# Seven early loads made four, and two of them issued from ScalarE's queue

## The chip, the cores and the metric

The kernel runs on the 8 cores of one Trainium2 chip. Each core computes 2 of the 16 batch entries, with no traffic between cores. The metric is the device time in microseconds of the slowest core.

## What is computed

A decoder layer of three sublayers, each followed by a residual sum and a layer norm. The change touches what feeds the first one, an autocorrelation over the feature axis (512 long):

```python
f = jnp.fft.rfft(xh, axis=-1)
corr = jnp.fft.irfft(f * jnp.conj(f), n=L, axis=-1)
weights, delay = jax.lax.top_k(corr, top_k)          # top_k = 6
tmp_corr = jax.nn.softmax(weights, axis=-1)
# x rolled by each delay, weighted and summed
x = _layernorm(x + _L0_attn_ref(x), axis=-1)
x = _layernorm(x + _L0_xattn_ref(x, ctx_4096, Wq, Wk, Wv, Wo), axis=-1)   # keys and values from context and x
x = _layernorm(x + _L0_ffn_ref(x, ...), axis=-1)     # low-rank corrected feed-forward
```

## The kernel before

A core holds its 128 rows (2 x 64) turned, as four chunks of 128 features by 128 rows (XT, CTX). Everything stays in on-chip memory; weights come in once. Each engine has its own instruction list, written out by hand, and the lists are tied by semaphores: `loaded[...]` for transfers (16 when one has landed), others by name. There is no scheduler: the order in the text is the order on the engine.

The Fourier transforms are matmuls with DFT matrices. The forward ones are in FT: slots 0 and 1 for even frequencies, 4 and 5 for odd ones, both loaded; slots 2, 3 and 6 are made from them by ScalarE with alternated or turned sign (L555, L557). The inverse ones are in IT. CONSTS holds the odd cosines for the inverse of the correlation, columns for the variance, and a few scalars. EYE is the unit matrix, used to transpose. WKV holds the key and value weights.

The start of the program, in the order of its dependences:

- TensorE (PE) begins with 7 matmuls on zeros, `keep_busy`, L273.
- VectorE (DVE) folds x into sums and differences (FOLD, L776 and L777) once xT has landed. PE multiplies FOLD by the even matrices (`even_spectrum`, L228, 8 passes) and the odd ones (`odd_spectrum`, L233 to L236). Half the even matmuls wait for the sign-turned slots.
- ScalarE (ACT) squares the spectra, PE turns them into the correlation (L285 to L291; L290 and L291 read CONSTS), and DVE finds the 6 largest lags and builds a row of weights WF, in two halves (L786 to L801).
- Meanwhile PE runs 3 more `keep_busy` matmuls and then 9 of the 12 chunks of the context's keys, `context_keys(range(0, 9))`, L258, from CTX and the key weights. They stand in PE's list ahead of the transposes of WF (`turn_pair`, L241), so the transposes wait for both WF and these 9 chunks.
- After the transposes come the spectrum of the weights (L228 to L236 again, on WT), the product of spectra on DVE (L811, L814), the inverse transform (L313 to L318) and the layer norm's scale. Then queries, keys, values, attention, the output projection and the feed-forward follow, nearly all bound by PE or DVE.
- GpSimd (POOL) rounds low-rank weights when their load `b13` has landed (L711), then the value weights (L716), then takes the root for the first layer norm (L708).

All loads are issued by SyncE (SP) at L189, in this order: xT, even matrices, odd matrices, CONSTS, CTX, EYE, key weights, inverse matrices, `wq0`, value weights, `b13`, the rest. An operation of float32 on PE is two passes, so 9 chunks show as 18.

Of the kernel before, what the change touches and what calls it, by code (L numbers as in the profile page):

```python
# [42 lines left out]
def dft_tables():  # L43

    g = np.arange(P)
    j = np.arange(P)
    alt = (-1.0) ** g
    even = 2 * np.pi * np.outer(j, 2 * g) / D  # L50
# [18 lines left out]
    consts = np.concatenate([co.T * 2.0 / D, np.zeros((P, 1)), power, np.full((P, 1), -0.5), low, alt[:, None]], 1)  # L69
    return tuple(a.astype(np.float32) for a in (fwd_even, fwd_odd, inverse, consts, np.eye(P)))  # L70


def decoder_layer(nc, xT, ctxT, wkT, wvT, wqT, woT, w13, w2T, a13, b13, a2, fwd_even, fwd_odd, inverse, consts, eye, out):
    ctx = ExitStack()
    with ctx:
# [28 lines left out]
        XT, ROWSB, CTX = sb("XT", [KD, ROWS]), sb("ROWSB", [D]), sb("CTX", [KD, ROWS])  # L104
        IT, CONSTS, EYE, CI = sb("IT", [6, P]), sb("CONSTS", [LAGS + 7]), sb("EYE", [P])[:], sb("CI", [LAGS])
# [46 lines left out]
        names = ["xT", "ctx", "fwd_even", "fwd_odd", "inverse", "consts", "eye", "wk", "wv", "bs"]  # L152
# [34 lines left out]
        def _(sp):  # L187
# [33 lines left out]
        def _(pe):  # L221
            def even_spectrum(dst, src, done):

                for im in range(2):
# [63 lines left out]
            pe.wait_ge(loaded["consts"], 16)  # L288
# [9 lines left out]
            pe.wait_ge(loaded["eye"], 16)  # L298
# [246 lines left out]
        def _(act):  # L545
# [66 lines left out]
            act.activation(X1H[:], X1N[:], ACT.Copy).then_inc(x1_hi, 1)  # L612
            act.activation(CTXH[:], CTX[:], ACT.Copy).then_inc(ctx_hi, 1)
# [77 lines left out]
        def _(pool):  # L691
# [26 lines left out]
            pool.wait_ge(loaded["consts"], 16)  # L718
# [4 lines left out]
            pool.tensor_tensor(X1L[:], X1N[:], X1H[:].bitcast(F32), ALU.subtract).then_inc(x1_lo, 1)  # L723
            pool.wait_ge(ctx_hi, 1)
            pool.tensor_tensor(CTXL[:], CTX[:], CTXH[:].bitcast(F32), ALU.subtract).then_inc(ctx_lo, 1)
# [17 lines left out]
        def _(dve):  # L743
# [34 lines left out]
            dve.wait_ge(loaded["fwd_even"], 16)  # L778
# [176 lines left out]
def _kernel_inputs(inp):  # L955
# [41 lines left out]
ORDER = ["xT", "ctxT", "wkT", "wvT", "wqT", "woT", "w13", "w2T", "a13", "b13", "a2", "fwd_even", "fwd_odd", "inverse", "consts", "eye"]  # L997
# [13 lines left out]
```

## Time and profile before

| | us |
|---|---|
| runs | 81.68 and 81.36, median 81.52 |
| the profiled execution | 81.46 |
| its span on the slowest core (5) | 79.7 |
| spans of cores 0, 1, 5 | 79.4, 79.6, 79.7 |
| spans of cores 2, 3, 6, 7 | 78.0, 78.0, 78.1, 78.0 |
| span of core 4 | 76.9 |

The span runs from a core's first instruction to its last; the profiled execution's own time is 1.76 us longer (81.46 less 79.7). On core 5, PE is busy 69.2 us (87% of the span), DVE 42.9, ACT 39.9 and POOL 34.4. The engines' shares say little here, since the change is all in the first 15 us. The rows to read are those of single cores: eight cores run the same program, and they differ only by when their transfers land and what clock their TensorE is granted.

### The profile page before, as it was taken

What the parts mean: (1) busy time and instruction counts of PE and PEld (TensorE: products, weight loads), DVE (VectorE), ACT (ScalarE), POOL (GpSimd) and SP (SyncE); (2) the same over time, 40 slices, a digit from 0 to 9 for tenths busy, and PEclk for the clock granted to TensorE, in tenths of its full rate; (3) what the DMA queues carried; (4) which work ended last, traced back from release to release, by engine and by line L of the source; (5) the groups of instructions that cost most, each with busy time, mean ns of one, the idle gap of its engine ahead of it and who ended that gap; (6) DMA issues with size and microseconds to landing.
All of it is one profiled execution on the core that took longest, in us unless ns stands there. A gap on an engine that the chain in (4) does not pass through costs nothing.

```text
span 79.7 us, 1324 instructions; the slowest of 8 cores (76.9 to 79.7 us)
## 1 busy us (share of the span) xinstructions
PE 69.2 (87%) x469; PEld 60.3 (76%) x469; DVE 42.9 (54%) x113; ACT 39.9 (50%) x107; POOL 34.4 (43%) x29
## 2 busy tenths in 40 slices
PE   4999429998899999999998999999999999999500
PEld 1388029797798989999987968988986899996300
DVE  1040892056305803423407997999978753796550
ACT  6137282103129479999849679995001435431000
POOL 6800200032549983949800972999960030400020
PEclk9999995699999999999999999999999999999985
DMA  1889899999999999999989600000000000000003
GB/s 6 256 87 247 268 366 281 285 290 327 336 333 357 339 364 316 248 234 343 335 299 328 271 15 0 0 0 0 0 8 0 0 0 0 0 0 8 0 0 132
DMA packets 3858, 13.31 MB, mean 167 GB/s; under 512 B 908, under 2 KB 1932, under 8 KB 3596
## 3 DMA queue, kind: packets, MB, share of 16 engines
q1 hardware_dynamic: 3708, 13.09, 53.8%
q10 hardware_dynamic: 144, 0.13, 0.5%
q8 instruction: 4, 0.07, 0.3%
q14 instruction: 2, 0.02, 0.1%
HBM read 12.83 MB, written 0.26 MB: 164 GB/s over the span
## 4 chain that ended last, share of the span: by engine, by line
PE 46%; DVE 18%; issue 14%; DMA 10%; SPq 3%; ACT 3%; POOL 1%; POOLq 1%; DVEq 1%
PE bank L250 14%; DMA WKV<-in_wkT 10%; PE bank L347 5%; PE bank L258 5%; DVE OTL L880 4%; PE bank L475 3%; SPq L189 3%; DVE PT L855 2%; DVE OTH L871 2%; DVE OTL L878 2%; PE bank L273 2%; PE bank L267 2%; PE bank L265 2%; PE bank L266 2%; PE bank L370 2%
## 5 line engine op out<-in xcount | busy, mean ns | idle before, releaser
L729 POOL TENSOR_TENSOR WOL<-WO,WOH 128x1536 fp32r<-128x1536 f32 x4 | 13.9, 3478 | 9.5 <-ACT WOH L619 9.5
L250 PE MATMUL bank<-XT,WQ 128*128 128x128 f32 x72 | 8.5, 275 | 0.0
L250 PEld LDWEIGHTS bank<-XT,WQ 128*128 128x128 f32 x72 | 8.3, 192 | 0.0
L708 POOL TENSOR_TENSOR RSTD<-vh,CONSTS 128x1 f32<-128x1 f32 x3 | 1.7, 557 | 13.9 <-DVE vh L765 11.8
L258 PE MATMUL bank<-CTX,WKV 128*128 128x128 f32 x24 | 4.5, 354 | 2.6 <-DMA WKV<-in_wkT 2.6
L273 PE MATMUL bank<-BUSY 128*128 128x512 bf16 x17 | 5.7, 483 | 1.2 <-DVE BUSY L772 1.2
L258 PEld LDWEIGHTS bank<-CTX,WKV 128*128 128x128 f32 x24 | 4.1, 259 | 3.1 <-issue 3.1
L370 PE MATMUL bank<-WOH,OTH 128*128 128x256 f32 x24 | 6.3, 298 | 0.0
L732 POOL TENSOR_TENSOR W13L<-W,WKVR 128x688 fp32r<-128x688 f32 (+1 forms) x2 | 6.3, 3149 | 0.0
L619 ACT ACTIVATE WOH<-WO 128x1536 fp32r<-128x1536 f32 x4 | 5.9, 1484 | 0.1
L370 PE MATMUL bank<-WOL,OTH 128*128 128x256 f32 x24 | 5.8, 280 | 0.0
L637 ACT ACTIVATE bank<-bank,nb 128x128 f32<-128x128 f32 x16 | 5.4, 339 | 0.7 <-DVE nb L840 0.6
L370 PE MATMUL bank<-WOH,OTL 128*128 128x256 f32 x24 | 5.4, 285 | 0.1
L347 PE MATMUL bank<-KC,QC 96*128 96x128 f32 x32 | 4.4, 282 | 0.6 <-ACT QC L629 0.4
L347 PEld LDWEIGHTS bank<-KC,QC 96*128 96x128 f32 x32 | 3.9, 191 | 1.2 <-issue 1.2
L840 DVE TENSOR_REDUCE nb<-bank 128x4 f32<-128x512 f32 x4 | 2.8, 691 | 3.6 <-PE bank L347 3.6
L370 PEld LDWEIGHTS bank<-WOH,OTH 128*128 128x128 f32 x24 | 4.2, 188 | 0.3 <-issue 0.3
L273 PEld LDWEIGHTS bank<-BUSY 128*128 128x128 bf16 x17 | 1.8, 115 | 3.3 <-issue 1.4
L370 PEld LDWEIGHTS bank<-WOL,OTH 128*128 128x128 f32 x24 | 4.2, 188 | 0.0
L365 PE MATMUL bank<-PT,VB 128*96 128x256 f32 x16 | 4.2, 384 | 0.0
L370 PEld LDWEIGHTS bank<-WOH,OTL 128*128 128x128 f32 x24 | 3.9, 188 | 0.3 <-DVE OTL L880 0.3
L671 ACT ACTIVATE XN<-ROWSB,m 128x512 f32<-128x512 f32 x1 | 0.7, 722 | 6.5 <-DVE m L911 6.5
(194 smaller groups left out, 171.7 us busy)
## 6 DMA issues: line engine op xcount, KB each, us to landing
WQ<-in_wqT SPq DMA_DIRECT2D x4, 768.0 KB, 13.4
WO<-in_woT SPq DMA_DIRECT2D x4, 768.0 KB, 20.3
W<-in_w SPq DMA_DIRECT2D x1, 1376.0 KB, 10.8
A<-in_a SPq DMA_DIRECT2D x1, 1376.0 KB, 9.2
WKV<-in_wkT SPq DMA_DIRECT2D x1, 768.0 KB, 7.7
WKV<-in_wvT SPq DMA_DIRECT2D x1, 768.0 KB, 11.9
W<-in_w2T SPq DMA_DIRECT2D x1, 768.0 KB, 12.3
XT<-in_xT SPq DMA_DIRECT2D x1, 256.0 KB, 3.1
```

What stands on the lines that cost most here:

```text
L250: ins = pe.matmul(dst[:, m * P:(m + 1) * P], wts[:, k, m * P:(m + 1) * P], act[:, k, :], start=i == 0, stop=i == KD - 1)
L258: ins = pe.matmul(kproj[:, m * P:(m + 1) * P], WK[:, j, m * P:(m + 1) * P], CTX[:, j, :], start=j == 0, stop=j == KD - 1)
L273: pe.matmul(dst[:], BUSY[:, 0:P], BUSY[:], start=True, stop=True)
L347: ins = pe.matmul(s_b[v % 2][:, u * P:(u + 1) * P], q, KC[0:HD, v, 2 * b:2 * b + 2].rearrange("p a b -> p (a b)"), start=True, stop=True)
L365: ins = pe.matmul(pv_b[v][0:HD, b * 2 * P:(b + 1) * 2 * P], VB[:, b, v * HD:(v + 1) * HD], PT[:, v % 2, 2 * b:2 * b + 2, :].rearrange("p a ...
L370: return pe.matmul(wo_acc[n][:, 0:HALF], heads[:, v % 2, m, :], wts[:, v, m, n * HALF:(n + 1) * HALF], start=start, stop=stop)
L619: act.activation(WOH[:, v], WO[:, v], ACT.Copy).then_inc(wo_hi, 1)
L637: ins = act.activation(s_b[v % 2][:, u * P:(u + 1) * P], s_b[v % 2][:, u * P:(u + 1) * P], ACT.Exp, bias=nb[:, v % 2, u:u + 1], accum_out= ...
L729: pool.tensor_tensor(WOL[:, v], WO[:, v], WOH[:, v].bitcast(F32), ALU.subtract).then_inc(wo_lo, 1)
L732: pool.tensor_tensor(W13L[:, q], W13[:, q], W13H[:, q].bitcast(F32), ALU.subtract).then_inc(w13_lo, 1)
L840: dve.tensor_reduce(nb[:, v % 2, :], s_b[v % 2][:].rearrange("p (u k) -> p u k", u=4), AX.X, ALU.max, negate=True).then_inc(max_ready, 1)
L880: ins = dve.tensor_tensor(lo[HD:P, m], src[HPC * m:HPC * (m + 1), CH], hi[HD:P, m].bitcast(F32), ALU.subtract)
```

## The change

The host packs the constants behind x in one tensor (xT, now 128 x 648), the unit matrix behind the context (ctxT, 128 x 640), and the two even and two odd matrices in one (fwd, 128 x 512). Seven loads become four: X_CONSTS, CTX_EYE, FT and WKV's keys. The first two are issued by SP; fwd and the key weights are issued by ACT, ahead of everything else on it. The odd matrices move from slots 4 and 5 of FT to 2 and 3, and the turned even ones from 2 and 3 to 4 and 5. Waits for the odd matrices, CONSTS and EYE become waits for the packed tensors. The arithmetic is the same.

```diff
@@ SyncE
             load("xT", XT[:], xT)
-            load("fwd_even", FT[:, 0:2], fwd_even)
-            load("fwd_odd", FT[:, 4:6], fwd_odd)
-            load("consts", CONSTS[:], consts)
-            load("ctx", CTX[:], ctxT)
-            load("eye", EYE, eye)
-            load("wk", WK, wkT)
+            load("xT", X_CONSTS[:], xT)
+            load("ctx", CTX_EYE[:], ctxT)
             load("inverse", IT[:, 0:3], inverse)
@@ TensorE
             pe.wait_ge(folded, 1)
-            pe.wait_ge(loaded["fwd_even"], 16)
+            pe.wait_ge(loaded["fwd"], 16)
             even_spectrum(xspec[0], FOLD, spec_ps)
             pe.wait_ge(folded, 2)
-            pe.wait_ge(loaded["fwd_odd"], 16)
             odd_spectrum(xspec[1], FOLD, spec_ps)
...
-            pe.wait_ge(loaded["consts"], 16)
+            pe.wait_ge(loaded["xT"], 16)
...
-            pe.wait_ge(loaded["eye"], 16)
+            pe.wait_ge(loaded["ctx"], 16)
@@ ScalarE
+            act.dma_start(FT[:, 0:4], fwd).then_inc(loaded["fwd"], 16)
+            act.dma_start(WK, wkT).then_inc(loaded["wk"], 16)
             act.wait_ge(eps_set, 1)
             load_table(0, ACT.Exp)
-            act.wait_ge(loaded["fwd_even"], 16)
+            act.wait_ge(loaded["fwd"], 16)
             for j, sign in enumerate((1.0, -1.0)):
-                act.activation(FT[:, 2:4, j::2], FT[:, 0:2, j::2], ACT.Copy, scale=sign).then_inc(turned_even, 1)
-            act.wait_ge(loaded["fwd_odd"], 16)
-            act.activation(FT[:, 6], FT[:, 5], ACT.Copy, scale=-1.0).then_inc(turned_odd, 1)
+                act.activation(FT[:, 4:6, j::2], FT[:, 0:2, j::2], ACT.Copy, scale=sign).then_inc(turned_even, 1)
+            act.activation(FT[:, 6], FT[:, 3], ACT.Copy, scale=-1.0).then_inc(turned_odd, 1)
@@ VectorE
-            dve.wait_ge(loaded["fwd_even"], 16)
+            dve.wait_ge(loaded["fwd"], 16)
```

On SyncE the start of the list changes as follows (names are destination and source; the numbers are partitions and 4-byte elements of each).

```order
-L189 DMA XT<-in_xT 128x512
-L189 DMA FT<-in_fwd_even 128x256
-L189 DMA FT<-in_fwd_odd 128x256
-L189 DMA CONSTS<-in_consts 128x136
-L189 DMA CTX<-in_ctxT 128x512
-L189 DMA EYE<-in_eye 128x128
-L189 DMA WKV<-in_wkT 128x1536
+L189 DMA X_CONSTS<-in_xT 128x648
+L189 DMA CTX_EYE<-in_ctxT 128x640
 L189 DMA IT<-in_inverse 128x384
 L189 DMA WQ<-in_wqT 128x1536
```

The inverse matrices are now SyncE's third transfer, and were its eighth; the key weights are gone from its list.

On ScalarE the list of before begins so (the first activation fills the function table; the waits name semaphores).

```order
L548 ACT_TABLE_LOAD
L548 ACTIVATE junk<-epsb 128x1 [waits eps_set]
L555 ACTIVATE FT<-FT 128x128 [waits in_fwd_even]
L555 ACTIVATE FT<-FT 128x128
L557 ACTIVATE FT<-FT 128x128 [waits in_fwd_odd]
```

And that of the changed kernel.

```order
L544 DMA FT<-in_fwd 128x512
L545 DMA WKV<-in_wkT 128x1536
L542 ACT_TABLE_LOAD
L542 ACTIVATE junk<-epsb 128x1 [waits eps_set]
L551 ACTIVATE FT<-FT 128x128 [waits in_fwd]
L551 ACTIVATE FT<-FT 128x128
L552 ACTIVATE FT<-FT 128x128
```

Two transfers are issued ahead of the table load, and the three sign turns hang on one transfer instead of two. TensorE's list keeps its order.

## Rows read from the trace of the kernel before

**Rows 1.** Spans and mean granted TensorE clock of single cores.

```profile
core 0: 79.4 us, clock 0.959
...
core 4: 76.9 us, clock 0.994
core 5: 79.7 us, clock 0.962
core 6: 78.1 us, clock 1.000
```

**Rows 2.** Chain that ended last, core 5: start us, us, what.

```profile
3.52 7.74 DMA WKV<-in_wkT
```

**Rows 3.** Timeline of core 5: start us, us, engine, line; idle before, releaser.

```profile
0.74 1.28 ACT L548 ACT_TABLE_LOAD   x1 [0.74 <-PEq L1004]
0.74 0.38 SPq L189 DMA_DIRECT2D XT<-in_xT  x1
...
3.52 0.43 SPq L189 DMA_DIRECT2D WKV<-in_wkT  x1
3.83 0.43 DVE L776 TENSOR_TENSOR FOLD<-XT 128x256 f32<-128x256 f32 x1 [2.69 <-DMA XT<-in_xT]
...
11.40 3.54 PE L258 MATMUL bank<-CTX,WKV 128*128 128x128 f32 x18 [2.62 <-DMA WKV<-in_wkT]
...
11.76 0.43 DVE L799 TENSOR_TENSOR WF<-WM 128x256 f32<-128x256 f32 x1
...
14.73 0.99 PE L241 MATMUL bank<-EYE,WF 128*128 128x128 f32 x4
```

**Rows 4.** Timeline of core 4, the fastest.

```profile
9.96 2.25 PE L258 MATMUL bank<-CTX,WKV 128*128 128x128 f32 x18 [1.32 <-DMA WKV<-in_wkT]
...
11.62 0.43 DVE L799 TENSOR_TENSOR WF<-WM 128x256 f32<-128x256 f32 x1
...
12.19 0.68 PE L241 MATMUL bank<-EYE,WF 128*128 128x128 f32 x4
```

**Rows 5.** Timeline of core 6, at the full granted clock throughout.

```profile
4.54 2.08 PE L228 MATMUL bank<-FOLD,FT 128*128 128x128 f32 x8 [0.17 <-DVE FOLD L777]
...
5.75 0.31 ACT L557 ACTIVATE FT<-FT 128x128 f32<-128x128 f32 x1 [0.80 <-DMA FT<-in_fwd_odd]
6.45 0.60 PE L233 MATMUL bank<-FOLD,FT 128*128 128x256 f32 x2
...
12.37 0.42 DVE L799 TENSOR_TENSOR WF<-WM 128x256 f32<-128x256 f32 x1
...
13.37 0.60 PE L241 MATMUL bank<-EYE,WF 128*128 128x128 f32 x4
14.22 1.16 PE L228 MATMUL bank<-WT,FT 128*128 128x128 f32 x8 [0.26 <-ACT WT L597]
```

**Rows 6.** Core 5 by stretches; last columns PE clock, DMA share, GB/s.

```profile
2.00:4.00 2.00, 2.00 (x6) 0.61 (x4) 0.17 (x1) 0.23 (x2) 1.75 (x1) 1.00 0.84 255
4.00:6.00 2.00, 2.00 (x11) 1.67 (x11) 0.84 (x4) 0.75 (x3) 0.00 (x0) 1.00 0.83 89
6.00:8.00 2.00, 1.85 (x15) 1.62 (x14) 0.00 (x0) 1.56 (x6) 0.00 (x0) 1.00 1.05 244
8.00:10.00 2.00, 0.77 (x5) 0.16 (x2) 1.64 (x6) 0.46 (x3) 0.45 (x2) 1.00 0.88 276
10.00:12.00 2.00, 0.60 (x5) 0.63 (x6) 1.85 (x5) 1.82 (x7) 0.00 (x0) 1.00 1.02 359
12.00:14.00 2.00, 2.00 (x12) 2.00 (x11) 0.52 (x2) 0.50 (x2) 0.00 (x0) 0.53 0.98 283
```

**Rows 7.** Core 4, GpSimd.

```profile
17.12 0.26 POOL L711 CAST B13H<-B 128x86 fp32r<-128x86 f32 x1 [8.49 <-DMA B<-in_b]
...
20.30 0.56 POOL L708 TENSOR_TENSOR RSTD<-vh,CONSTS 128x1 f32<-128x1 f32 x1 [1.08 <-ACT vh L605]
```

**Rows 8.** DMA issues, core 5: destination, source, KB each, us from issue to landing.

```profile
CONSTS<-in_consts SPq DMA_DIRECT2D x1, 68.0 KB, 5.3
```

More of the change, by code:

```diff
@@ L54, in dft_tables @@
     co, so = np.cos(odd), np.sin(odd)
-    fwd_even = np.stack([ere, eim], 1)
-    fwd_odd = np.stack([co, so], 1)
+    fwd = np.stack([ere, eim, co, so], 1)
     weight = np.full((P, 1), 2.0)
@@ L69, in dft_tables, with decoder_layer @@
     consts = np.concatenate([co.T * 2.0 / D, np.zeros((P, 1)), power, np.full((P, 1), -0.5), low, alt[:, None]], 1)
-    return tuple(a.astype(np.float32) for a in (fwd_even, fwd_odd, inverse, consts, np.eye(P)))
-def decoder_layer(nc, xT, ctxT, wkT, wvT, wqT, woT, w13, w2T, a13, b13, a2, fwd_even, fwd_odd, inverse, consts, eye, out):
+    return tuple(a.astype(np.float32) for a in (fwd, inverse, consts, np.eye(P)))
+def decoder_layer(nc, xT, ctxT, wkT, wvT, wqT, woT, w13, w2T, a13, b13, a2, fwd, inverse, out):
     ctx = ExitStack()
@@ L103, in decoder_layer @@
         WVL = sb("WVL", [KD, KV * HD], F32R)
-        XT, ROWSB, CTX = sb("XT", [KD, ROWS]), sb("ROWSB", [D]), sb("CTX", [KD, ROWS])
-        IT, CONSTS, EYE, CI = sb("IT", [6, P]), sb("CONSTS", [LAGS + 7]), sb("EYE", [P])[:], sb("CI", [LAGS])
+        X_CONSTS, ROWSB, CTX_EYE = sb("X_CONSTS", [D + LAGS + 7]), sb("ROWSB", [D]), sb("CTX_EYE", [D + P])
+        XT, CTX = (t[:, 0:D].rearrange("p (k r) -> p k r", k=KD) for t in (X_CONSTS, CTX_EYE))
+        IT, CONSTS, EYE, CI = sb("IT", [6, P]), X_CONSTS[:, D:], CTX_EYE[:, D:], sb("CI", [LAGS])
         CE, CQ, ODD_COS = FT[:].rearrange("p t n -> p (t n)")[:, 0:LAGS], CONSTS[:, 0:LAGS], CONSTS[:, 0:P]
@@ L150, in decoder_layer @@
             bk[3], bk[6], bk[6], bk[2], [bk[0], bk[1], bk[2], bk[5]], [bk[7], bk[4], bk[6], bk[3]], [bk[7], bk[0], bk[1]], [bk[4], bk[6]])
-        names = ["xT", "ctx", "fwd_even", "fwd_odd", "inverse", "consts", "eye", "wk", "wv", "bs"]
+        names = ["xT", "ctx", "fwd", "inverse", "wk", "wv", "bs"]
         names += [f"wq{v}" for v in range(KV)] + [f"wo{v}" for v in range(KV)] + ["a13", "b13", "w13", "w2", "a2"]
@@ L611, in _ @@
             act.wait_ge(x1n_out, 2)
-            act.activation(X1H[:], X1N[:], ACT.Copy).then_inc(x1_hi, 1)
-            act.activation(CTXH[:], CTX[:], ACT.Copy).then_inc(ctx_hi, 1)
+            act.activation(X1H[:], X1N, ACT.Copy).then_inc(x1_hi, 1)
+            act.activation(CTXH[:], CTX, ACT.Copy).then_inc(ctx_hi, 1)
             def round_out(v):
@@ L722, in _ @@
             pool.wait_ge(x1_hi, 1)
[L723 removed]
+            pool.tensor_tensor(X1L[:], X1N, X1H[:].bitcast(F32), ALU.subtract).then_inc(x1_lo, 1)
             pool.wait_ge(ctx_hi, 1)
[L725 removed]
+            pool.tensor_tensor(CTXL[:], CTX, CTXH[:].bitcast(F32), ALU.subtract).then_inc(ctx_lo, 1)
             for v in range(KV):
@@ L987, in _kernel_inputs @@
     d["a2"] = a2.reshape(R, 4, FQ)
-    d["fwd_even"], d["fwd_odd"], d["inverse"], d["consts"], d["eye"] = dft_tables()
+    d["fwd"], d["inverse"], consts, eye = dft_tables()
     maps = []
@@ L992, in _kernel_inputs @@
         cc = c[core * BC:(core + 1) * BC].reshape(ROWS, D)
-        maps.append({"xT": t3(xc), "ctxT": t3(cc), **d})
+        maps.append({"xT": np.concatenate([t3(xc).reshape(P, D), consts], 1), "ctxT": np.concatenate([t3(cc).reshape(P, D), eye], 1), **d})
     return maps
-ORDER = ["xT", "ctxT", "wkT", "wvT", "wqT", "woT", "w13", "w2T", "a13", "b13", "a2", "fwd_even", "fwd_odd", "inverse", "consts", "eye"]
+ORDER = ["xT", "ctxT", "wkT", "wvT", "wqT", "woT", "w13", "w2T", "a13", "b13", "a2", "fwd", "inverse"]
 def kernel(**inputs):
```

9 lines of the change are left out of this document (4 added, 5 removed).

## The prediction

> **What bounds the kernel now.** I read the spans of the cores first, since the time is the slowest core's. They fall in three classes: core 4 at 76.9 us, cores 2, 3, 6 and 7 about 78.1 like core 6, cores 0, 1 and 5 at 79.4 to 79.7, and the last class has a mean granted clock near 0.96 [rows 1]. So a spread of 2.8 us stands among cores that run one program, and something that varies between them is on the path.
>
> The chain of waits of core 5 names it: the load of the key weights, issued at 3.52 us and 7.74 us under way, and behind it come the 18 passes of L258 that need it and the transposes of L241 [rows 2, 3]. The timelines of single cores show where each class comes from. On core 4 the passes start at 9.96 and take 2.25 us, and the transposes start at 12.19, right behind WF, whose first half is done at 11.62 + 0.43 = 12.05 [rows 4]. On core 6 WF's half is done at 12.37 + 0.42 = 12.79, but the transposes start at 13.37 [rows 5]: 0.6 us are lost to the key weights. On core 5 WF's half is done at 12.19 and the transposes start at 14.73, 2.5 us later; PE idled 2.62 us for the key weights, and then the 18 passes took 3.54 us instead of 2.25 [rows 3], because the granted clock fell to 0.53 in the stretch from 12 to 14 us [rows 6], the lower of its two levels (1.2 GHz against 2.4). Before that fall PE had been busy 0.77 us of 2 and 0.60 us of 2 [rows 6].
>
> From the start of the transposes to the end every core takes the same: 76.9 - 12.19 = 64.7 on core 4, 78.1 - 13.37 = 64.7 on core 6, 79.7 - 14.73 = 65.0 on core 5, whose transposes still ran at the low clock (0.99 us against 0.68 and 0.60) [rows 1, 3, 4, 5]. So whatever moves the transposes moves the end by as much. That is the number the rest is built on.
>
> **The issue of the key weights.** It moves from SyncE's seventh place (3.52 us) to ScalarE's second. SyncE's first transfer is issued at 0.74 and takes 0.38 us to issue; ScalarE starts at 0.74 too [rows 3], so fwd is issued at 0.74 and the key weights at about 1.2, 2.3 us earlier. What stands behind on ScalarE is the table load of 1.28 us, pushed from 0.74 to about 1.7 and done by 3.1; ScalarE's next need is the matrices, at about 4.2, so this costs nothing.
>
> Issue is not landing. Ahead of and with the key weights the core needs x, four matrices, CONSTS, CTX, EYE and themselves, 128 partitions times 3,336 elements (the seven rows of SyncE's list) of 4 bytes: 1.71 MB. By 11.26, when they landed on core 5, the stretches had moved 0.51 + 0.18 + 0.49 + 0.55 + about 0.45 MB [rows 6] = 2.2 MB: half a megabyte of later transfers had overtaken. The stretch from 4 to 6 us moved only 89 GB/s, where the neighbours moved 255 and 244, at nearly the same busy share (0.83); that is when CONSTS was under way, issued at 2.1 (SyncE issues one every 0.46 us), 68 KB that took 5.3 us to land [rows 8]. That its small rows cause the dip is my reading, not something a row shows. Bounds for the landing after: at best the dip is gone with the small rows, and 1.71 MB at 255 GB/s from 2 us is done at 8.7. At worst the dip stays and the two queues share evenly; ScalarE's queue carries 1.05 MB (fwd and key weights), so 2.1 MB must have moved, which was so at 11.0. I take 9.5 to 10, nearer the best, since SyncE's rows (2.5 KB) are shorter than the key weights' (6 KB) and the seven transfers are four.
>
> What landing is enough? The 18 passes need 2.25 us [rows 4] and must be done when WF is, at 12.0 to 12.9. So everything up to 9.8 to 10.6 is as good as 8.7. The wait for the key weights then leaves the path, and what is late next is DVE's chain to WF. PE's idle time shrinks from 2.6 us in one piece to about 1.3 at most before the passes, as on core 4, whose clock didn't fall. So the low-clock stretch goes too: with it core 5 would be at 12.19 + 0.1 + 64.7 = 77.0.
>
> **The start of the spectrum.** The cost of the change is here. x came alone first; now X_CONSTS (332 KB) shares the transfer engines with fwd (262 KB). Lower bound: it lands later only by its 70 KB more, 0.27 us at 255 GB/s. Upper bound: both land when x and all four matrices did, as late as 5.7 on core 6, where ScalarE began the odd matrices' sign turn at 5.75 [rows 5]. I take FOLD 0.6 us later than now (3.83 on core 5), which puts PE's first spectrum matmul at about 5.1 on core 6, where it was 4.54. Core 6 ran these 8 passes in 2.08 us, where the same 8 passes later took 1.16 [rows 5], so until about 6.4 its matmuls were slow although the granted clock reads 1.00, and a start 0.6 later loses less than 0.6: of the 1.91 us of slow passes (0.24 each) 1.35 remain, enough for 5.7 passes; the other 2.3 at 1.16 / 8 = 0.15 add 0.3, and the block ends at 6.8 against 6.45. So WF is 0.3 us later on core 6; on cores of the quick kind it is up to 0.6 later, but from 12.05. Bounds for this term: 0 and 0.7 (fwd at 5.75, its two sign turns of 0.53 us, six passes behind them).
>
> **The other edits.** The wait for CONSTS at L290 becomes one for xT, long met; what it hid was short beside the squares that L290 waits for as well, and I count nothing. EYE with CTX is landed before it is needed, since the key passes ahead need CTX as well. The inverse matrices come earlier. The loads behind, `b13` above all, hold the same bytes ahead of them: on core 4 it landed at 17.1 and the root that follows it still waited 1.08 us for ScalarE [rows 7], so that cover is 1.1 us; if `b13` came over a microsecond later, POOL would take the place. After the start, every queue is as before.
>
> **The sum.** Core 6 becomes the slowest: WF's half at 12.79, 0.1 to the transposes, 0.3 for the spectrum, 64.7 behind: 77.9 us. The profiled time is 1.76 above its span (81.46 against 79.7), so 79.7 us. The profiled execution is 0.06 under the median, which changes nothing. That is 1.8 us or 2.2% below 81.52.
>
> **The rivals.**
>
> *A second queue brings no bandwidth.* The key weights land near 11 as now, since all early transfers share the same engines, whose busy share is already 0.83 to 1.05 from 2 us on [rows 6]. For it: these shares, and the half megabyte that overtakes. Against: the 89 GB/s in a stretch with share 0.83 says that time was lost to something other than bytes, and the order of bytes counts also at a fixed rate. Then PE idles as long and the clock falls on some cores: 81.2. The Trainium skill has this as a rule ("DMA: Bandwidth & Descriptors", section "Issuing engines are not separate DMA queues"): transfers started from different engines interleave on the same ones, and a second issuer saves only the time of issuing. By that rule alone the time would be this rival's; the trace agrees with it as far as the shares near 1 go, and no row of before has two issuers at once.
>
> *The spectrum starts late.* All of fwd has to land before the first spectrum matmul, where half did. If it lands as the odd matrices did on core 6 or later, and DVE's chain moves by 0.9 instead of 0.3, the key weights being in time: 80.3.
>
> *Slower.* The key weights, on the other queue beside SyncE's inverse matrices, `wq0` and value weights, get less than half of the engines. At a third, 3 times 1.05 MB must move, which at 280 GB/s from 2.2 MB at 11.3 is 14.5 us: 3.2 us later than now and 84.6. It makes the kernel slower once they land after 11.4, by over 2% after 12.9. Against: each queue has its turn, and their rows are the longest.
>
> *All cores as core 4.* The dip disappears altogether and x is hardly later: WF at 12.1 to 12.3 everywhere, 12.3 + 64.7 = 77.0, and 78.8.
>
> **How the numbers follow.** Chances: the forecast 0.45 (79.7), no bandwidth 0.18 (81.2), spectrum late 0.15 (80.3), slower 0.06 (84.6), all as core 4 0.16 (78.8). A change of 2%, about what a measurement of this kernel can tell from none, lies at 79.9 and 83.2. Faster by more: all of the last case and 0.36 of the forecast's 0.45, 0.52. Within: 0.09 + 0.18 + 0.15 = 0.42. Slower: 0.06. The range goes from the case of core 4, 78.8, over the rival without bandwidth to 81.4, leaving out the slower one and the edges.
>
> **What would show it.** In the profile after: the key passes start before 10.6 on every core with an idle time under 1.5 us ahead; the transposes start within 0.15 us of WF's first half; the granted clock is 1.00 from 10 to 16 us on all cores; the first spectrum matmul starts at 4.9 to 5.2, not 4.3 to 4.6; from the transposes to the end 64.7 us; spans within 1 us of each other. It is wrong if the key passes still start near 11, if PE waits for fwd beyond 5.5, or if the clock falls at another place, such as the gap between the key passes and the transposes, which is new.

## The result and the profile after

The changed kernel takes 83.97 us (median of 11 runs, 83.63 to 84.46) against 81.81 for the kernel before in the same rounds (10 runs). The ratio is 1.027, 95% interval 1.024 to 1.031: slower by 2.7%, where I forecast 2.2% faster. The profiled execution took 83.82 us, 1.8 us above its span. Ratios here and below are taken over the undisturbed executions of both kernels, since in some executions pairs of cores have a granted clock of about 0.82 and the time is up to 9% longer, and so a ratio can differ from the quotient of two medians.

The spans of its cores, which answer to [rows 1]:

```profile
core 0: 77.1 us, clock 0.997
core 1: 80.2 us, clock 0.990
core 2: 82.0 us, clock 0.995
core 3: 79.8 us, clock 0.993
core 4: 81.9 us, clock 0.942
core 5: 77.4 us, clock 0.988
core 6: 80.7 us, clock 0.986
core 7: 80.5 us, clock 0.960
```

I had forecast spans within 1 us of each other. They spread over 4.9 us. Cores 0 and 5 are where the forecast had them (77.0 to 77.9); the other six are worse than anything before. Core 2 has a mean clock of 0.995, so a fall of the granted clock, as its column shows it, isn't what makes it the slowest.

The chain of waits of core 2, which answers to [rows 2]: start us, us, what.

```profile
0.74 6.44 DMA X_CONSTS<-in_xT
7.20 0.44 DVE FOLD L771
7.68 2.08 PE bank L223 x8
```

The chain no longer begins with the key weights. It begins with x. The timeline of core 2 (to be read against [rows 5]):

```profile
0.74 0.40 ACTq L544 DMA_DIRECT2D FT<-in_fwd  x1
...
1.17 0.46 ACTq L545 DMA_DIRECT2D WKV<-in_wkT  x1
...
1.19 3.17 PE L268 MATMUL bank<-BUSY 128*128 128x512 bf16 x7 [1.19 <-DVE BUSY L767]
...
7.20 0.43 DVE L771 TENSOR_TENSOR FOLD<-X_CONSTS 128x256 f32<-128x256 f32 x1 [6.06 <-DMA X_CONSTS<-in_xT]
...
7.68 2.08 PE L223 MATMUL bank<-FOLD,FT 128*128 128x128 f32 x8 [3.33 <-DVE FOLD L771]
...
12.12 0.68 PE L284 MATMUL bank<-X_CONSTS,SQ 128*128 128x129 f32 x2
...
13.62 2.17 PE L253 MATMUL bank<-CTX_EYE,WKV 128*128 128x128 f32 x18
...
16.77 0.42 DVE L794 TENSOR_TENSOR WF<-WM 128x256 f32<-128x256 f32 x1
...
17.34 0.68 PE L236 MATMUL bank<-CTX_EYE,WF 128*128 128x128 f32 x4 [1.55 <-DVE WF L794]
```

And that of core 0, the fastest.

```profile
4.75 1.32 PE L223 MATMUL bank<-FOLD,FT 128*128 128x128 f32 x8 [0.39 <-DVE FOLD L771]
...
7.52 0.46 PE L284 MATMUL bank<-X_CONSTS,SQ 128*128 128x129 f32 x2
...
9.95 2.25 PE L253 MATMUL bank<-CTX_EYE,WKV 128*128 128x128 f32 x18 [1.11 <-DMA WKV<-in_wkT]
...
11.83 0.43 DVE L794 TENSOR_TENSOR WF<-WM 128x256 f32<-128x256 f32 x1
...
12.40 0.68 PE L236 MATMUL bank<-CTX_EYE,WF 128*128 128x128 f32 x4 [0.20 <-DVE WF L794]
```

On core 0 the steps of the forecast came true: key passes at 9.95, WF's half done at 12.26, transposes at 12.40, and 64.7 us from there to the end. On core 2 the first spectrum matmul stands at 7.68 instead of 4.54 on core 6 before [rows 5], since PE idled 3.33 us for FOLD and DVE 6.06 us for x. The key passes then wait for nothing; they are late because what stands ahead of them is late.

Core 2 after against core 6 before: the start costs 7.68 - 4.54 = 3.14 us. From the first spectrum matmul to WF it is 16.77 - 7.68 = 9.09 us against 12.37 - 4.54 = 7.83 [rows 5], 1.26 more. From WF's start to the transposes it is 0.57 against 1.00, 0.43 less, which is the key weights' wait that went. Sum 3.97, and 17.34 - 13.37 is 3.97. The end follows: 82.0 - 17.34 = 64.7.

The 1.26 us are TensorE's pace: from its first spectrum matmul to the end of the correlation PE took 12.97 - 7.68 = 5.29 us on core 2 and 8.57 - 4.54 = 4.03 on core 6 before, where the next matmuls on zeros begin. One line of core 2, the same 8 passes early and late: duration of one in ns (min/median/max), first and last start in us.

```profile
L223 PE MATMUL bank<-FOLD,FT x8: 421/421/582, 7.7 to 9.3; 128*128 128x128 f32 x8
...
L223 PE MATMUL bank<-WT,FT x8: 275/275/377, 18.2 to 19.1; 128*128 128x128 f32 x8
```

In the timeline the early 8 take 2.08 us, 0.26 each, and the same 8 on FOLD take 1.32 on core 0. So after idling from 4.36 to 7.68 the engine was slow, although the column of the granted clock reads 1.00 in that stretch; the matmuls stay slow up to the correlation (L284 takes 0.68 us at 12.12, and 0.46 on core 0). The duration of a known matmul shows this, the clock column doesn't. A gap in PE's work isn't all of it: on core 6 before it idled only 0.17 us ahead of the same 8 passes and they took 2.08 too [rows 5], and on core 5 after it idled 0.89 and they took 1.23.

On cores 4 and 7 a fall that the column does show comes on top, behind the new gap of up to 1.55 us between key passes and transposes. Core 7 falls to 0.50 at 16 to 18 us, and from its transposes to the end it takes 65.9 us instead of 64.7. Core 4 reads 0.75 at 10 to 12 us already, falls to 0.50 behind its transposes and takes 65.7 from them (stretch, then PE clock, DMA share and GB/s at the row's end):

```profile
18.00:20.00 2.00, 2.00 (x9) 1.82 (x9) 1.12 (x2) 0.14 (x1) 0.24 (x1) 0.50 1.00 316
```

When did the transfers land? KB and us from issue to landing, core 2:

```profile
WKV<-in_wkT ACTq DMA_DIRECT2D x1, 768.0 KB, 10.4
...
X_CONSTS<-in_xT SPq DMA_DIRECT2D x1, 324.0 KB, 6.4
...
FT<-in_fwd ACTq DMA_DIRECT2D x1, 256.0 KB, 6.6
```

And core 0:

```profile
WKV<-in_wkT ACTq DMA_DIRECT2D x1, 768.0 KB, 8.6
...
X_CONSTS<-in_xT SPq DMA_DIRECT2D x1, 324.0 KB, 3.5
...
FT<-in_fwd ACTq DMA_DIRECT2D x1, 256.0 KB, 3.8
```

X took 3.5 to 4.3 us on cores 0, 3, 5 and 7, and 4.9 to 6.4 on cores 1, 2, 4 and 6. The same stretch of all cores says why. Core 0 to core 7 in order, 0 to 4 us, GB/s last:

```profile
0.00:4.00 4.00, 2.81 (x7) 0.88 (x7) 0.28 (x2) 1.49 (x2) 3.10 (x10) 1.00 0.56 164
...
0.00:4.00 4.00, 2.81 (x7) 0.89 (x7) 0.28 (x2) 1.49 (x2) 3.10 (x10) 1.00 0.47 101
...
0.00:4.00 4.00, 2.81 (x7) 0.89 (x7) 0.28 (x2) 1.49 (x2) 3.10 (x10) 1.00 0.37 111
...
0.00:4.00 4.00, 2.81 (x7) 0.88 (x7) 0.28 (x2) 1.49 (x2) 3.10 (x10) 1.00 0.51 148
...
0.00:4.00 4.00, 2.81 (x7) 0.89 (x7) 0.28 (x2) 1.49 (x2) 3.10 (x10) 1.00 0.38 97
...
0.00:4.00 4.00, 2.81 (x7) 0.87 (x7) 0.28 (x2) 1.49 (x2) 3.10 (x10) 1.00 0.54 160
...
0.00:4.00 4.00, 2.81 (x7) 0.89 (x7) 0.28 (x2) 1.49 (x2) 3.10 (x10) 1.00 0.36 96
...
0.00:4.00 4.00, 2.81 (x7) 0.89 (x7) 0.28 (x2) 1.49 (x2) 3.10 (x10) 1.00 0.57 152
```

In each pair of neighbours (0 and 1, 2 and 3, 4 and 5, 6 and 7) one core moved 148 to 164 GB/s and the other 96 to 111. The first group are the cores with the early x. By 4 us they had moved 0.59 to 0.66 MB. X_CONSTS and fwd are 128 x (648 + 512) x 4 bytes = 0.594 MB, all of it needed ahead of the first spectrum matmul: most of it was in, and x landed at 4.2 to 5.0. The others had moved 0.38 to 0.44 MB. On core 2 a slower stretch followed, which the other seven, at 198 to 266 GB/s, hadn't:

```profile
4.00:6.00 2.00, 0.36 (x1) 0.00 (x0) 0.00 (x0) 0.00 (x0) 0.00 (x0) 1.00 1.00 128
```

By 7.2 us, when x landed, core 2 had moved 1.00 MB, so 0.41 MB of other loads had gone ahead of the last of x and fwd. The kernel before needed x and the even matrices alone, 0.393 MB, in its first 4 us, and moved 107 to 133 GB/s (0.43 to 0.53 MB) on every core.

### The profile page after: what moved, and what is told of

Its sections match the earlier page's. It is cut to its first block, busy times and chain, and to the rows that moved or that the text cites. A ratio compares the mean times of both kernels' runs of the same rounds, so it can differ in the third digit from the quotient of the medians.

```text
span 82.0 us, 1320 instructions; the slowest of 8 cores (77.1 to 82.0 us)
## 1 busy us (share of the span) xinstructions
PE 69.4 (85%) x469; PEld 60.7 (74%) x469; DVE 42.9 (52%) x113; ACT 39.7 (48%) x107; POOL 34.3 (42%) x29
## 3 DMA queue, kind: packets, MB, share of 16 engines
q10 hardware_dynamic: 432, 1.18, 5.6%
## 4 chain that ended last, share of the span: by engine, by line
PE 47%; DVE 23%; issue 14%; DMA 8%; ACT 3%; POOL 1%; POOLq 1%; DVEq 1%
PE bank L245 13%; DMA X_CONSTS<-in_xT 8%; PE bank L341 5%; DVE OTL L875 4%; PE bank L223 4%; PE bank L469 3%; DVE PT L850 2%; DVE OTH L866 2%; DVE OTL L873 2%; PE bank L268 2%; PE bank L262 2%; PE bank L260 2%; PE bank L261 2%; PE bank L364 2%; PE bank L307 1%
## 5 line engine op out<-in xcount | busy, mean ns | idle before, releaser
L245 PE MATMUL bank<-X_CONSTS,WQ 128*128 128x128 f32 x72 | 8.5, 275 | 0.0
L245 PEld LDWEIGHTS bank<-X_CONSTS,WQ 128*128 128x128 f32 x72 | 8.3, 192 | 0.0
L703 POOL TENSOR_TENSOR RSTD<-vh,X_CONSTS 128x1 f32<-128x1 f32 x3 | 1.7, 556 | 13.9 <-DVE vh L760 11.8
L223 PEld LDWEIGHTS bank<-FOLD,FT 128*128 128x128 f32 x8 | 1.8, 327 | 4.2 <-DVE FOLD L771 4.2
L223 PE MATMUL bank<-FOLD,FT 128*128 128x128 f32 x8 | 2.1, 441 | 3.3 <-DVE FOLD L771 3.3
## 6 DMA issues: line engine op xcount, KB each, us to landing
WKV<-in_wkT ACTq DMA_DIRECT2D x1, 768.0 KB, 10.4
W<-in_w2T SPq DMA_DIRECT2D x1, 768.0 KB, 11.7
```

The costliest lines, as they stand in the source:

```text
L223: ins = pe.matmul(dst[:, im * ROWS:(im + 1) * ROWS], FT[:, 4 * k + im], src[:, k, :], start=k == 0, stop=k == 1)
L245: ins = pe.matmul(dst[:, m * P:(m + 1) * P], wts[:, k, m * P:(m + 1) * P], act[:, k, :], start=i == 0, stop=i == KD - 1)
```

## The experiments

The ratios are to the kernel before, from runs on the same chip, with their 95% intervals; its own median there was 81.6 to 82.7 us, but for the last three runs. "First matmul" is the range over the cores of the start of the first spectrum matmul; it was 4.15 to 4.59 before and 4.75 to 7.68 after.

### Is it the merging, the second queue, or both?

All four packed loads on SyncE, in the old order:

```diff
+            load("fwd", FT[:, 0:4], fwd)
             load("ctx", CTX_EYE[:], ctxT)
+            load("wk", WK, wkT)
@@ ScalarE
-            act.dma_start(FT[:, 0:4], fwd).then_inc(loaded["fwd"], 16)
-            act.dma_start(WK, wkT).then_inc(loaded["wk"], 16)
```

> All four packed loads from SyncE's queue, in the order x with constants, matrices, context, key weights. The arithmetic is the same. Theory A (two queues: x shares the transfer engines with the matrices from the first byte, so its tail falls into the slow stretch of 4 to 6 us): with one queue x has the engines alone again, FOLD starts at 3.8 to 4.2 us on every core instead of 4.3 to 7.2, and the time is 80 to 81.5, at or under the kernel before. Theory B (packing: x and the matrices are larger, and all of them are waited for): FOLD or the first spectrum matmul is still at 5 or later on some cores, and the time is 83 to 84. Theory C (the key weights' long rows): between them, since the key weights are issued at 2.1 instead of 1.2.

Measured: 82.92 us, 1.001 (0.996 to 1.006). FOLD at 3.76 to 4.57, first matmul 4.87 to 5.96, key passes at 10.4 to 11.5 (10.0 to 11.4 before). The time fits neither theory A nor B, though FOLD is nearly back where it was (3.49 to 3.83). Merging alone costs nothing that is clear of the interval, and brings nothing.

The seven loads of before, with the matrices and the key weights on ScalarE's queue:

```diff
-            load("fwd_even", FT[:, 0:2], fwd_even)
-            load("fwd_odd", FT[:, 4:6], fwd_odd)
-            load("wk", WK, wkT)
@@ ScalarE
+            act.dma_start(FT[:, 0:2], fwd_even).then_inc(loaded["fwd_even"], 16)
+            act.dma_start(FT[:, 4:6], fwd_odd).then_inc(loaded["fwd_odd"], 16)
+            act.dma_start(WK, wkT).then_inc(loaded["wk"], 16)
```

> The kernel before with nothing packed, but even matrices, odd matrices and key weights issued from ScalarE's queue. Theory A: FOLD is late on some cores as in the changed kernel (5 to 7 us), and the time is 83 to 84. Theory B: FOLD at 3.8 to 4.3 and the key weights earlier, 79.5 to 80.5.

Measured: 82.20 us, 0.994 (0.987 to 1.001). FOLD 3.77 to 4.71, first matmul 4.25 to 5.19, key passes 10.3 to 11.2. Neither forecast came true. The second queue alone costs nothing either, and PE gets to the key passes only about 0.3 us earlier. It is the two together that delay x.

The packed loads with the key weights alone on ScalarE's queue (fwd is SyncE's second):

```diff
             load("xT", X_CONSTS[:], xT)
+            load("fwd", FT[:, 0:4], fwd)
@@ ScalarE
-            act.dma_start(FT[:, 0:4], fwd).then_inc(loaded["fwd"], 16)
```

> The changed kernel with the matrices on SyncE's queue behind x; only the key weights are issued from ScalarE, at 0.74 us. Theory A and theory C say alike that x is late, since another queue has rows from the first byte: FOLD at 5 to 7 us, 83 to 85, and worse than the changed kernel if long rows matter. Theory B: 83 to 84 with FOLD no later than in the changed kernel. If FOLD is at 4 here, it is the matrices beside x that hurt, and the key weights do not.

Measured: 87.91 us, 1.063 (1.053 to 1.074), worse than forecast: FOLD 5.78 to 8.15, first matmul 7.76 to 10.22, transposes 16.9 to 20.0. Here 0.79 MB that nobody needs before 10 us travel beside the 0.594 MB that everybody waits for. Against the merged loads on one queue (1.001) a single load has moved, and the kernel is 6% slower, so this does more than save time at the issue: it changes what arrives first. The key weights also start 1.4 us sooner (0.75 instead of 2.1); no run parts the early issue from the second queue.

The same with the key weights in four transfers with rows of 1.5 KB instead of 6 KB:

```diff
-            pe.wait_ge(loaded["wk"], 16)
+            pe.wait_ge(loaded["wk"], KD * 16)
...
-            act.dma_start(WK, wkT).then_inc(loaded["wk"], 16)
+            for k in range(KD):
+                act.dma_start(WK[:, k], wkT[:, k]).then_inc(loaded["wk"], 16)
```

> The kernel with only the key weights on ScalarE's queue from 0.74 us, now as four transfers with rows of 1.5 KB instead of one with rows of 6 KB; the same bytes in the same queue. If each queue has its turn row by row, so that long rows take most of the engines, x and the matrices get more here: FOLD at 4.5 to 5.5 instead of 5.8 to 8.2, time 83 to 85 instead of 87.9. If bytes are shared evenly, or the slow stretch alone decides, no change: 87 to 88.5.

Measured (two runs): 85.16 us, 1.047 (1.029 to 1.064). FOLD 4.23 to 6.43, first matmul 6.12 to 8.43, both 1.6 to 1.8 us earlier. Shorter rows help in part. But the four issues now stretch from 0.75 to 2.6 us, so fewer of these bytes are on their way at first, and the run doesn't say which of the two did it.

### Do the key weights beside x delay x?

The changed kernel, with the key weights issued by ScalarE only once fwd has landed:

```diff
-            act.dma_start(WK, wkT).then_inc(loaded["wk"], 16)
...
             act.wait_ge(loaded["fwd"], 16)
+            act.dma_start(WK, wkT).then_inc(loaded["wk"], 16)
```

> The changed kernel, but ScalarE issues the key weights only after the matrices have landed (at about 4.3 us instead of 1.2); x and the matrices still start side by side on two queues. Theory C (rows of the key weights, running ahead on the second queue, hold up the last rows of x and the matrices): FOLD at 3.9 to 4.6 us on every core instead of 4.3 to 7.2, time 81 to 82.5. Theory A (the matrices side by side with x are enough): FOLD still up to 6 or 7, time 83.5 to 84.5.

Measured: 88.23 us, 1.085 (1.074 to 1.095). FOLD is at 4.41 to 7.21, as in the changed kernel, so with fwd ahead of them the key weights aren't what delays x; the packed loads on two queues suffice without them. What costs here is another thing, and I hadn't seen it coming: the key weights, issued at 6.64 us on core 0, are taken by PE at 16.7. Queue and kind, packets, MB, share, first from 6.6 to 10.5 us and then from 10.5 to 17:

```profile
q1 hardware_dynamic: 282, 1.18, 100.6%
...
q1 hardware_dynamic: 383, 1.36, 64.1%
q10 hardware_dynamic: 144, 0.79, 38.8%
```

ScalarE's queue (q10) had nothing else to do and moved not one packet in the 3.9 us after the issue. SyncE had issued down to the output projection's weights by then (from 5.98 on), and its queue filled all 16 engines. Here a load on an empty second queue didn't get a turn beside what the first had issued.

The same with 9 and 11 matmuls on zeros instead of 7 and 3:

> The kernel of e5_keys_after_matrices with the same 9 and 11 matmuls on zeros: the packed loads without the key weights in the way and without clock gaps. If x is on time there, WF at 12 to 12.8 us and the key passes as late as their weights, at 11 to 12: 80 to 81. If the key weights issued at 4.3 land only at 12 or later, they end what the rest gives: 81 to 82.

Measured: 89.11 us, 1.092 (1.079 to 1.106), key passes at 15.3 to 18.4, where 80 to 82 us was forecast. More matmuls on zeros don't help here; the landing sets the time.

### How much of the loss is TensorE's pace?

The changed kernel with 15 instead of 7 matmuls on zeros at the start, which keep PE busy to 6.4 to 7.4 us:

```diff
-            keep_busy(turned[0], 7)
+            keep_busy(turned[0], 15)
```

> The changed kernel with 15 instead of 7 matmuls on zeros at the start, so that TensorE has no gap before the spectrum; it touches no transfer. It splits the loss into late data and low clock. The zeros end at 6 to 7.5 us, x lands as before (up to 7.2). If the low clock of the spectrum and correlation is a real part of the loss, the slowest core gains about 1.5 us: 82 to 82.8. If only the landing counts, 84 or a little more, as quick cores now wait for the zeros.

Measured: 82.45 us, 0.997 (0.993 to 1.002). x is about as late as ever (FOLD 4.51 to 6.71), yet the loss is gone. Core 4, where FOLD came at 6.19:

```profile
3.73 3.66 PE L268 MATMUL bank<-BUSY 128*128 128x512 bf16 x9
7.22 1.05 PE L223 MATMUL bank<-FOLD,FT 128*128 128x128 f32 x8
...
14.61 0.68 PE L236 MATMUL bank<-CTX_EYE,WF 128*128 128x128 f32 x4 [1.17 <-DVE WF L794]
```

The 8 passes take 1.05 us, not 2.08, and the first spectrum matmul at 7.22 leads to transposes at 14.61, 7.39 later; core 2 of the changed kernel needed 17.34 - 7.68 = 9.66. So the pace is worth about 2.3 us of that path, more than the 1.26 of the comparison with core 6, which was itself slow for its first 8 passes [rows 5].

The kernel before with the same remedy:

```diff
-            keep_busy(turned[0], 7)
+            keep_busy(turned[0], 9)
...
-            keep_busy(turned[0], 3)
+            keep_busy(turned[0], 11)
```

> The kernel before with more matmuls on zeros: 9 instead of 7 at the start and 11 instead of 3 before the context keys; nothing else is changed. It tests the other half of the forecast, what the low clock after the wait for the key weights costs: that TensorE has no gap of 2.6 us ahead of the key passes, so no core should show the low clock between 11 and 16 us. If that is 1.3 to 1.6 us on the slowest core as the forecast had it: 80 to 80.5 on the scale of 81.8. If it isn't the gap that lowers the clock: no change, 81.8.

Measured: 80.25 us, 0.986 (0.980 to 0.991), spans 77.3 to 78.3, granted clock 1.00 from 10 to 20 us on every core. Core 7 first, then the key passes of core 3:

```profile
5.01 1.91 PE L228 MATMUL bank<-FOLD,FT 128*128 128x128 f32 x8
...
8.95 2.54 PE L273 MATMUL bank<-BUSY 128*128 128x512 bf16 x11
11.33 2.17 PE L258 MATMUL bank<-CTX,WKV 128*128 128x128 f32 x18
...
13.34 0.67 PE L241 MATMUL bank<-EYE,WF 128*128 128x128 f32 x4
```

```profile
11.35 2.25 PE L258 MATMUL bank<-CTX,WKV 128*128 128x128 f32 x18 [0.91 <-DMA WKV<-in_wkT]
```

On core 7 the key weights have landed at 10.5, and the matmuls on zeros hold PE to 11.33. On core 3 PE waits for them to 11.35, as late as on core 5 before, but the passes take 2.25 us and not 3.54 [rows 3]. WF itself comes no earlier than before (11.7 to 12.9 us against 11.6 to 12.4), and the 8 first passes still take up to 1.91, so the gain lies in the key passes. So of what I wanted from early key weights, the part that was the clock is to be had without touching a load. This is the fastest kernel measured. Beside it the changed kernel with 15 matmuls on zeros (0.997) is still 1.1% slower: against a kernel that has the same kind of remedy, late data do cost.

### Which part of the combination delays x?

x alone in rows of 2 KB, the constants as SyncE's second load:

```diff
-            load("xT", X_CONSTS[:], xT)
+            load("xT", X_CONSTS[:, 0:D], xT)
+            load("consts", X_CONSTS[:, D:], consts)
```

> The changed kernel with one merge undone: x (rows of 2 KB) is SyncE's first transfer again and the constants are its second; context with unit matrix third; the four matrices and the key weights on ScalarE's queue as in the change. Theory A (x is late because a larger X_CONSTS, with rows of 2592 bytes, ends in the slow stretch from 4 to 6 us that every kernel here shows): DVE's fold starts at 3.5 to 4.5 us on all cores, as in the kernel before, and the spectrum then waits for the matrices only, at 4.5 to 6; ratio 0.99 to 1.01. Theory B (the second queue with rows of 2 KB beside x is what delays): the fold stays at 4.3 to 7 us on the late cores and the ratio at 1.02 to 1.03.

(The waits for the constants follow their own load.) Measured: 82.77 us, 1.017 (1.010 to 1.025); FOLD 3.90 to 5.52, first matmul 4.38 to 6.30. Between the two theories: about a third of the loss goes with the constants' 70 KB, an estimate that the intervals leave wide.

X_CONSTS in rows of 2816 bytes instead of 2592:

```diff
-        X_CONSTS, ROWSB, CTX_EYE = sb("X_CONSTS", [D + LAGS + 7]), sb("ROWSB", [D]), sb("CTX_EYE", [D + P])
+        X_CONSTS, ROWSB, CTX_EYE = sb("X_CONSTS", [D + 192]), sb("ROWSB", [D]), sb("CTX_EYE", [D + P])
```

> The changed kernel with the rows of X_CONSTS padded by zeros from 2592 to 2816 bytes, a multiple of 256; nothing else differs. Theory D (rows that aren't a multiple of 256 bytes stall the transfers): fold at 3.7 to 4.5 us on all cores and a ratio of 0.99 to 1.01. Theories A and B: as the changed kernel or a little later, fold 4.3 to 7.2, ratio 1.02 to 1.04.

(The host pads with zeros.) Measured: 84.01 us, 1.029 (1.025 to 1.033), FOLD 4.17 to 6.47. Rows of a multiple of 256 bytes don't help; theory D falls.

The even and odd matrices as two transfers on ScalarE's queue:

```diff
-            act.dma_start(FT[:, 0:4], fwd).then_inc(loaded["fwd"], 16)
+            act.dma_start(FT[:, 0:2], fwd_even).then_inc(loaded["fwd"], 16)
+            act.dma_start(FT[:, 2:4], fwd_odd).then_inc(loaded["fwd_odd"], 16)
```

> The changed kernel with the even and the odd matrices as two transfers (rows of 1 KB) on ScalarE's queue, ahead of the key weights; all other merges kept. Theory B in the form that the two queues take turns by rows, so that long rows on one slow the other: x comes earlier on the late cores, fold 3.8 to 5.5, ratio 1.00 to 1.01. Theory A: fold as in the changed kernel, 4.3 to 7.2, the first spectrum matmul 0 to 0.3 us earlier, ratio 1.02 to 1.03.

(The waits for the odd matrices are those of before.) Measured: 83.53 us, 1.019 (1.013 to 1.025). FOLD is at 4.10 to 5.25, up to 2 us earlier than in the changed kernel: with short rows beside it x comes sooner, which the theory of turns by rows asked for. Here too one issue became two, 0.43 us apart. But its ratio of 1.00 to 1.01 failed: PE now takes the key weights at 11.6 to 13.5.

Neither theory is complete. What the kernels with a late x have in common is that two neighbours move unequal amounts. GB/s from 0 to 4 us, range over the four pairs:

| kernel | lesser of a pair | greater | FOLD starts |
|---|---|---|---|
| before | 107 to 131 | 112 to 133 | 3.49 to 3.83 |
| before, more matmuls on zeros | 119 to 131 | 121 to 134 | 3.46 to 3.87 |
| merged, one queue | 130 to 138 | 149 to 161 | 3.76 to 4.57 |
| unmerged, two queues | 121 to 131 | 136 to 151 | 3.77 to 4.71 |
| x alone | 103 to 112 | 152 to 165 | 3.90 to 5.52 |
| matrices apart | 100 to 121 | 146 to 160 | 4.10 to 5.25 |
| changed kernel | 96 to 111 | 148 to 164 | 4.27 to 7.20 |
| rows padded | 96 to 119 | 146 to 174 | 4.17 to 6.47 |
| changed, 15 matmuls on zeros | 99 to 103 | 144 to 163 | 4.51 to 6.71 |
| keys alone on ScalarE | 97 to 101 | 149 to 165 | 5.78 to 8.15 |

The same stretch of cores 0 and 1 with one queue and merged loads, for comparison with 164 and 101 of the changed kernel:

```profile
0.00:4.00 4.00, 2.81 (x7) 0.89 (x7) 0.28 (x2) 1.49 (x2) 3.10 (x10) 1.00 0.47 136
...
0.00:4.00 4.00, 2.81 (x7) 0.89 (x7) 0.28 (x2) 1.49 (x2) 3.10 (x10) 1.00 0.56 161
```

The lesser share alone doesn't set the time: with the keys alone on ScalarE it is that of the changed kernel, and FOLD comes up to 1.5 us later. In the nine kernels with two queues and packed loads there are 36 pairs, and in all 36 the core with fewer GB/s has the later FOLD; in 35 it is the one that had moved less by 2 us (the 36th is a tie), so the one that starts first keeps the lead. Nor are unmerged loads on two queues always free of it: in the run with more matmuls on zeros below, core 7 moved 105 beside core 6's 154, and its FOLD came at 5.15. Contention between neighbours would look like this, and isn't shown. The Trainium skill ("HBM Reference", section "Specifications (TRN2)") says that the two cores of a memory domain share its bandwidth. But the pair of 0 and 1 moved 265 GB/s together in the changed kernel and 297 with one queue, so bandwidth used up between them isn't what these numbers show. Why packed loads on two queues do it stays open; that they do is shown.

### The slow stretch from 4 to 6 us

The kernel before with CONSTS's rows padded from 544 to 768 bytes:

```diff
-        IT, CONSTS, EYE, CI = sb("IT", [6, P]), sb("CONSTS", [LAGS + 7]), sb("EYE", [P])[:], sb("CI", [LAGS])
+        IT, CONSTS, EYE, CI = sb("IT", [6, P]), sb("CONSTS", [192]), sb("EYE", [P])[:], sb("CI", [LAGS])
```

> The kernel before with the constants' rows padded from 544 to 768 bytes, a multiple of 256. My reading at the prediction was that these small rows made the stretch from 4 to 6 us slow (89 GB/s on core 5). If row length or alignment is the cause, that stretch moves over 200 GB/s and the key weights land before 10 us: ratio 0.98. If the slow stretch has another cause, it stays at 90 to 170 GB/s and the ratio is 0.995 to 1.005.

(The host pads with zeros.) Measured: 81.57 us, 0.999 (0.995 to 1.002), and 115 to 197 GB/s in the stretch, 115 on core 3; before it was 72 to 169. The stretch is a little less slow and the time the same. My reading that the small rows are what causes it falls: it asked for over 200 GB/s, and with x alone (small rows of constants, packed loads, two queues) the stretch moves 193 to 231. In the changed kernel it is much weaker, 198 to 266 on seven cores and 128 on core 2; with merged loads on one queue it is 133 to 204.

The kernel before with all loads held back until the first matmuls on zeros are done:

```diff
+            sp.wait_ge(warm, 1)
             load("xT", XT[:], xT)
@@ TensorE
-            keep_busy(turned[0], 7)
+            keep_busy(turned[0], 7).then_inc(warm, 1)
```

> The kernel before, with SyncE waiting for the end of TensorE's first 7 matmuls on zeros (about 4.4 us) before it issues the first load: every load starts 3.6 us later. All kernels so far show a stretch from about 4 to 6 us in which little moves. If it belongs to the transfers (their count or bytes since the first), it shifts to about 7.6 to 9.6 us, x lands near 7 and the key weights near 15. If it belongs to the time since the start, it has passed by when the loads begin: no such stretch after 6 us, and the key weights land 1 to 2 us less late than the shift, near 13 to 13.5. The time as a whole is 2.5 to 5 us longer in either case.

Measured (one run): 84.3 us. Core 2 by stretches of 1 us, GB/s last:

```profile
6.00:7.00 1.00, 0.00 (x0) 0.00 (x0) 0.00 (x0) 0.00 (x0) 0.00 (x0) 1.00 1.10 338
7.00:8.00 1.00, 0.00 (x0) 0.00 (x0) 0.46 (x2) 0.09 (x1) 0.00 (x0) 1.00 0.67 108
8.00:9.00 1.00, 0.97 (x4) 0.87 (x5) 0.56 (x3) 0.60 (x3) 0.00 (x0) 0.60 1.06 161
```

The slow stretch moved with the loads, to 7 to 9 us, less deep (65 to 222 GB/s in single microseconds over all cores, against 48 to 130 from 4 to 5 us before): it belongs to the transfers and not to the time since the start. The key passes start at 13.8 to 15.3, 3.9 later than before on either end. What in the transfers makes it stays open.

### Both remedies together

The two queues of the unmerged kernel, and the merged loads on one queue, each with more matmuls on zeros:

```diff
-            keep_busy(turned[0], 7)
+            keep_busy(turned[0], 9)
...
-            keep_busy(turned[0], 3)
+            keep_busy(turned[0], 11)
```

> The unmerged loads with the matrices and key weights on ScalarE's queue (as in the earlier experiment), and 9 and 11 instead of 7 and 3 matmuls on zeros, so that the clock is kept. If the second queue in itself is worth something once the clock is out of the way, the key weights land up to 0.5 us earlier and the ratio is 0.975 to 0.98, better than the kernel before with the same matmuls on zeros (0.9855). If it isn't, 0.985 to 0.99.

```diff
-            keep_busy(turned[0], 7)
+            keep_busy(turned[0], 12)
...
-            keep_busy(turned[0], 3)
+            keep_busy(turned[0], 11)
```

> The merged loads all on SyncE's queue, with 12 and 11 instead of 7 and 3 matmuls on zeros. What merging costs with the clock kept: the first spectrum matmul starts 0.3 to 1 us later than in the kernel before with more matmuls on zeros (0.9855), since it waits for all four matrices, so the transposes start 0 to 0.5 us later: ratio 0.985 to 0.995. If merging brought the key weights in earlier, below 0.985.

All ten executions of the two had pairs of cores at a granted clock of 0.82 to 0.83, and five of seven of the kernel before beside them, so the medians (87.5 and 88.1) say nothing of the loads, and neither forecast is tested. Whether more matmuls on zeros make that fall likelier stays open. The other cores of the profiled runs have spans of 77.4 to 78.5 (unmerged, two queues) and 78.1 to 78.6 (merged, one queue), against 77.3 to 78.3 with the loads of before. These few spans show no gain from either edit of the loads.

## Why the prediction was wrong, step by step

**The tail of 64.7 us** held: 64.7 on six cores, 65.7 and 65.9 on two where the clock fell later. So did the 0.1 us from WF's half to the transposes (0.15). That the clock might fall behind the new gap ahead of the transposes was named as a sign of being wrong, and on cores 4 and 7 it did. Core 2, the slowest, hadn't this fall.

**The issue of the key weights** held: issued at 1.17 us (forecast 1.2). Their landing didn't. It was forecast at 9.5 to 10 with bounds of 8.7 and 11.0; it came at 9.6 to 12.2 (8.4 to 11.0 us from issue, by core), at 9.6 to 10.8 on the fast core of each pair and past the bound on the other four. The mean is 10.9, which is that of the kernel before (issued at 3.52, 6.3 to 7.7 us to landing), so the earlier issue brought nothing on average. The wait left the path of the slow cores only because PE got there later still.

**The start of the spectrum** is the step that failed, the term of 0.3 us in the sum with bounds of 0 and 0.7. WF started at 16.77 on core 2 against 12.37 on core 6 before, 4.40 us later. I took FOLD 0.6 us later and an upper bound of 5.7 for x and the matrices. On cores 0 and 5 FOLD came at 4.27 and 4.62, 0.4 and 0.8 later than 3.83 [rows 3]; on core 2 at 7.20, 3.4 later. I had divided bytes by the rate of one core of before, and nothing in that profile had two queues at work in the first microseconds or two neighbours that differ as much.

**"A start 0.6 later loses less than 0.6"** failed with it, and in its sign. I argued that the first passes are slow until 6.4 us anyway. With PE idle from 4.36 to 7.68 they are slow again, and so is all up to the correlation: the start cost 3.14 us and the block behind it 1.26 more. The longer run of matmuls on zeros, which gave back the 2.7%, shows that this pace is what made the late x dearer than the kernel before's own wait for the key weights.

**The dip at 4 to 6 us** was a wrong reading as to its cause, as said above. It entered the forecast as the better bound of the key weights and as a rival, not as a term of the sum.

**The rivals.** The mechanism that decided is that of "the spectrum starts late", with 3.1 us in place of its 0.9; its price of 80.3 was taken from one core of before and is 3.7 us too low. The rival of a second queue that brings no bandwidth had the landing right (near 11 as now) and the time wrong, since it kept x where it was. The slower rival (key weights after 11.4) did not decide: they landed at 11.6 on core 2, but PE got to them at 13.62. Its landing of 14.5 should have been 14.7 by its own figures (3.15 less 2.2 MB at 280 GB/s behind 11.3). The Trainium skill ("DMA: Bandwidth & Descriptors", section "Issuing engines are not separate DMA queues") says that transfers interleave whichever engine starts them, and that a second issuer saves issue time alone. By that rule the time would have been 81.2. The unmerged kernel (0.994) agrees with it; the key weights' move, which made 6%, doesn't, and neither do the 3.9 us in which ScalarE's queue moved no packet.

## What to carry to other kernels

Before packing loads or spreading them over queues, add up the bytes that the first matmul waits for and what travels beside them in the first microseconds; be wary of early loads on a second queue that aren't needed by then, and read the landing times of every core, neighbours in pairs, not of one. Where TensorE waits for data, check the duration of one known matmul behind the wait, and try matmuls on zeros that reach to the data's arrival: here that was worth more (1.4% on the kernel before, where they fill the wait for the key weights, and 3% on the changed one, where they fill the wait for x) than any order of the loads.

## What was unexpected of the hardware

- With the packed loads on two queues, one core of each pair of neighbours moved 148 to 164 GB/s in the first 4 us and the other 96 to 111; with one queue all were within 25 of their neighbour.
- A load issued at 6.64 us on a queue that was empty moved no packet before 10.5 us, while the other queue, with loads issued before and beside it, moved 1.18 MB.
- TensorE's matmuls early in the program run at about half pace although the granted clock reads 1.00: a pass on zeros takes 0.41 us from 3.73 on (9 in 3.66 us) and 0.23 from 8.95 on (11 in 2.54 us). That is about the ratio of the two levels of the clock (1.2 and 2.4 GHz) as the key passes show them, 18 in 4.18 us on core 2 of the run with the key weights behind the matrices, at a granted 0.50, against 2.25.
- In the kernel before every core's transfers slow down some 2 us after the first bytes, to 72 to 169 GB/s for 2 us, and the slow stretch moves when the first load does. In the changed kernel it is much weaker, 198 to 266 on seven cores of eight.
